# The last stage's six middle tiles: a loop on every engine, or the same instructions written out

**Profiler page.** How to read it: one execution, slowest core, us unless ns; L and a number is a source line. 1 busy time by engine, 2 the same in 40 slices (tenths; PEclk the granted TensorE clock), 3 DMA queues, 4 the chain that set the end, 5 groups by cost and what they waited for, 6 DMA issues and landing times.

```text
span 2052.3 us, 37446 instructions
## 1 busy us (share of the span) xinstructions
PE 1932.3 (94%) x15676; PEld 978.3 (48%) x15676; DVE 704.7 (34%) x1536; ACT 556.1 (27%) x1123; POOL 203.2 (10%) x184
## 2 busy tenths in 40 slices
PE   4899879999999999999998999999999999999977
PEld 2444543333333333333345566565756666575543
DVE  2677751121111121111224532433333233434323
ACT  1344312222222222222112233332423333242321
POOL 0233230000000000000001100000000000000000
PEclk8899979999999999999999999999999999999988
DMA  9644367999999999999882310000000000000000
GB/s 344 221 165 164 144 245 296 398 393 380 381 379 376 379 378 362 378 379 375 324 300 85 122 34 23 27 22 17 22 27 12 27 22 21 17 22 27 11 1 11
DMA packets 86255, 375.07 MB, mean 183 GB/s; under 512 B 7796, under 2 KB 25716, under 8 KB 53384
## 3 DMA queue, kind: packets, MB, share of 16 engines
q1 hardware_dynamic: 79368, 355.40, 45.2%
q0 software_dynamic: 6784, 18.09, 2.5%
HBM read 357.73 MB, written 16.45 MB: 182 GB/s over the span
## 4 chain that ended last, share of the span: by engine, by line
PE 87%; DVE 4%; issue 3%; ACT 2%; DMA 2%; POOL 1%; SPq 1%; DVEq 0%; POOLq 0%
PE ps L1379 38%; PE ps L1580 17%; PE ps L1562 16%; PE ps L1787 3%; PE ps L1570 2%; PE ps L1682 1%; PE ps L1588 1%; PE ps L1443 1%; ACT arena L710 1%; DMA arena<-in_x 1%; PE ps L1667 1%; POOL arena L558 1%; PE ps L1708 1%; PE ps L1389 1%; PE ps L1551 1%
## 5 line engine op out<-in xcount | busy, mean ns | idle before, releaser
L1379 PE MATMUL ps<-arena 128*128 128x512 f32 (+3 forms) x3120 | 893.6, 442 | 27.8 <-ACT arena L710 9.9
L1379 PEld LDWEIGHTS ps<-arena 128*128 128x128 f32 x3120 | 528.8, 193 | 356.1 <-issue 285.5
L1580 PE MATMUL ps<-arena 128*32 128x512 f32 x3072 | 373.6, 594 | 0.0
L1562 PE MATMUL ps<-arena 128*32 128x512 f32 x3072 | 364.0, 596 | 0.7 <-issue 0.6
L558 POOL TENSOR_TENSOR arena<-arena 128x1 f32<-128x1 f32 (+3 forms) x80 | 134.6, 1683 | 1031.0 <-DVE arena L948 556.8
L1176 DVE COPY arena<-ps 128x512 f32<-128x512 f32 x96 | 66.4, 691 | 482.6 <-PE ps L1580 482.6
L1562 PEld LDWEIGHTS ps<-arena 128*32 128x32 f32 x3072 | 109.4, 109 | 226.0 <-issue 226.0
L1580 PEld LDWEIGHTS ps<-arena 128*32 128x32 f32 x3072 | 100.3, 109 | 198.1 <-issue 195.7
L818 ACT ACTIVATE arena<-ps 128x512 f32<-128x512 f32 x96 | 57.3, 597 | 353.2 <-PE ps L1562 353.2
L848 ACT ACTIVATE arena<-ps,arena 128x257 f32<-128x257 f32 x128 | 60.6, 476 | 204.0 <-PE ps L1379 204.0
L1275 DVE TENSOR_REDUCE arena<-ps 128x1 f32<-128x257 f32 x128 | 54.2, 423 | 119.8 <-PE ps L1667 119.8
(11 more groups left out here) (199 smaller groups left out, 1336.8 us busy)
## 6 DMA issues: line engine op xcount, KB each, us to landing
arena<-in_w SPq DMA_DIRECT2D x64, 4096.0 KB, 13.7
arena<-in_ctxT SPq DMA_DIRECT2D x8, 2056.0 KB, 8.4
arena<-in_ctxT SPq DMA_DIRECT2D x32, 514.0 KB, 3.7
arena<-in_ctx SPq DMA_DIRECT2D x8, 2048.0 KB
xe_rows<-arena SPq DMA_DIRECT2D x8, 616.0 KB
arena<-in_b POOLq DMA_DIRECT2D x32, 154.0 KB, 7.3
y_rows<-arena POOLq DMA_DIRECT2D x32, 154.0 KB, 6.1
arena<-xe_rows SPq DMA_DIRECT2D x30, 154.0 KB
```

Source lines behind the costliest of these rows:

```text
L1379: ins = pe.matmul(dst, lhsT, rhs, start=(n == 0), stop=(n == len(pairs) - 1))
L1562: ins = pe.matmul(ps[q4[n], t, :], xeT[s][:, k, q4[t]], w1_sb[s][:, k, n * D:(n + 1) * D], start=(k == 0), stop=(k == KD - 1))
L1580: ins = pe.matmul(ps[q4[n], ST + t, :], hT[s][:, t, c, q4[n]], w2_sb[s][:, n * HB + c, :], start=(c == 0), stop=(c == HB - 1))
```

**Starting point.**

| | us |
|---|---|
| median of 3 runs (2052.76 to 2054.09) | 2053.24 |
| the profiled execution | 2053.86 |
| its span | 2052.3 |
| turns 1 to 6 of the last stage's loop, in the span | 1166.89 to 1872.24 |

**Task.**

```
x = x + _L0_attn_ref(_layernorm(x, axis=-1), ...)     # causal attention
x = x + _L0_ffn_ref(_layernorm(x, axis=-1), ...)      # 32 experts, top 2
x = x + _L1_xattn_ref(_layernorm(x, axis=-1), ctx_1024, ...)
x = x + _L1_attn_ref(_layernorm(x, axis=-1), ...)     # group norm, decayed attention, silu MLP
x = x + _L1_ffn_ref(_layernorm(x, axis=-1), ...)      # product with a matrix of frequencies
```

**Patch.** The loop of `phase_c` and that of SyncE become loops of the program that writes the kernel: six copies of the turn stand one behind another in each engine's program, with no branch and no register. The turn's instructions, their order and their waits are the same; tile numbers in waits and addresses are constants. `my.loop` and `my.leave` go, since `Steps` then counts on from turn to turn.

```diff
@@ phase_c
-            with eng.Fori(1, NT - 1) as i:
-                if my is not None:
-                    my.loop(i, per, 1)
+            for i in range(1, NT - 1):
                 interleave(PLAN_C, c=cross(i, True), t=tail(i - 1, one), h=head(i + 1))
-            if my is not None:
-                my.leave(NT - 1)
             if my is not None:
                 clear_two()
@@ SyncE
-            with sp.Fori(1, NT - 1) as i:
+            for i in range(1, NT - 1):
                 tile_c(i, True)
                 store(i - 1)
```

**Predicted.** TensorE, busy 94% of the span, was taken as the bound. Hole 16.63 plus clock falls 4.91 gave 21.5 us (21.6 by turn windows), other terms 0; from the 2053.24 median the forecast was 2031.6 us, range 2027.5 to 2040.

**Outcome.** The kernel now needs 1.2% less time.

The changed kernel takes 2028.24 us (median of 4 runs, 2027.15 to 2035.39) against 2053.0 beside it: ratio 0.9884, 95% interval 0.9863 to 0.9904. The forecast was 2031.6 in a range of 2027.5 to 2040. Two more sets of runs gave 2029.27 (ratio 0.9884, 0.9867 to 0.99) and 2035.99 (0.9914, 0.9892 to 0.9935); single runs of the three sets lie between 2027.15 and 2039.65, those of the kernel before beside them between 2048.53 and 2058.53.

A forecast was written before the change was run, and what follows sets the result against it.

The forecast's parts named there:

- (1) The hole: TensorE's 2.38 us idle after 8 of 32 score matmuls at five turn seams goes; 16.63 us saved.
- rival "slower": Written-out copies are not read fast enough, 24 dense stretches each waiting 2.38 us for code: 2089 us; chance 0.04.
- (2) The clock behind the hole: First output product runs at 0.68 to 0.70 clock in three of five seams; these falls go, 4.91 us saved.
- rival "half": Clock falls stay, or come at another gap of the turn: 4.9 us less gained, 2036.5 us; chance 0.07.
- (3) The sum: Over the six turns, 16.63 + 4.91 = 21.5 us saved; turn windows give 21.6 us.
- (4) Registers: Constant waits and addresses spare VectorE, ScalarE, GpSimd and SyncE instructions, but the gain lies under TensorE's work: 0.
- (5) VectorE: At the seam, VectorE's group sums (line 1237) end 1.5 us ahead of TensorE's need at line 1724: 0.
- (6) Code: Six copies' code read once instead of six times: 0 taken; upper bound 57 us of holes in 24 dense stretches.
- "no change": Branch is not the cause; the turn's top stalls on new code, and copies are new too: 2053.2 us; chance 0.04.
- (7) The last tile: Last tile, instructions unchanged, runs 21.6 us earlier with its own clock falls: 0 taken, +/- 4 us in the range.

The follow-up runs named there:

- two half kernels: Kernel before with only TensorE's six turns written out: 2035.33 us, ratio 0.9911; with only the four other engines' turns written out: 2052.25 us, ratio 0.9995.
- their half kernel: Kernel before with the turns of the four other engines written out and TensorE's loop kept: 2052.25 us, ratio 0.9995.

**Why the prediction was right.**

(1) The hole: 16.63 us expected. The seams now take 4.28 us, the exit's figure, so it is what was measured, and the reason given, TensorE's own control flow, holds by the two half kernels. The finer cause was open. It is not the branch itself but the reading of code behind it: the rival "slower" named that as a possibility, with the wrong outcome for the copies.

(2) The clock behind the hole: 4.91 us expected, and none of the six output products is slow any more. But the step took the falls as bound to the hole. In two of three profiles falls come back at the spectral product, 3.4 and 6.8 us. This is the rival "half", which I gave 0.07 and as all or nothing; it happens in part. The term was mis-sized: its 4.9 us came whole in one profile, to a third in another, and were more than eaten in the third. The range covered it.

(3) The sum: 21.5 us expected, 22.7 in the six turns of the first profile. The 1.1 us between them are in (4).

(4) Registers: 0 expected for the other engines, and their half kernel shows none. On TensorE itself, which the step left out, a written-out turn takes 113.77 us instead of 113.96, 1.1 us less in all, spread over stretches of thin matmuls. The kernel with TensorE alone written out has 113.77 too, and those with a loop on TensorE and no hole have 113.96, so it goes with TensorE's own constants.

(5) VectorE: 0 expected. Line 1720 waits for 1233 nowhere in the six turns. In the second turn VectorE is done at 1287.54 us, 1.5 us ahead of need, as expected:

```profile
1286.85 0.69 DVE L1233 TENSOR_REDUCE arena<-arena 128x16 f32<-128x512 f32 x1
```

```profile
1289.07 0.31 PE L1720 MATMUL ps<-arena 128*128 128x32 f32 x2
```

At the exit line 1720 still waits 0.64 us, as in the earlier trace rows.

(6) Code: 0 expected within 0 to 57 us. No idle by "issue" anywhere in the copies, so the slow rival falls, as does "no change". That the copies might need several times the packets was wrong: the loop had read its code again at each return, and somewhat more of it (10 packets where a copy has 7).

The Trainium skill (Runtime: NRT & Kernel Launch, Instruction fetch mechanics) says that a taken branch whose target is not in the current window of two blocks waits for a read of the target. The runs agree that a read is what is paid, by the place of the hole and the packets that come and go with it. They differ on the window, and there they decide: TensorE keeps a body of 1356 instructions (38 packets, no hole), which is five blocks and more. They also show that behind the branch the next block can be missing as well as the target's, so that 4 instructions more ahead of a loop decide over 17 us (2054.87 and 2037.68).

(7) The last tile: 0 within 4 us, and it came to 0.00 in the first profile, by chance, to 0.1 and -1.5 us in the other two.

What I had not priced is the scatter ahead of the turns, 4.1 us in the first profile. It brought that run, 2027.15, just under the low end of the range, and no step of mine foresaw that. Without it and with the falls of the other profiles the time is 2031 to 2038, around the forecast.

**What to carry to other kernels.**

Idle by "issue" at the same instruction of every turn, with the instruction queue moving more packets than the program's length asks for, was here the sign that a loop's body is read again at each return. Three ways removed the hole: to write the turns out, to shorten the body until it stays, or, cheapest, to move the loop's top a few instructions past the edge; the last leaves the body to be read again, and its waits cost 0.07 to 0.09 us each ahead of the loop. The one loop without that sign that was written out, the experts', gained nothing. A gain at full clock should be checked over several profiles: short idle gaps that remain, 0.69 us here, can take the clock's share back.

**What was not expected of the hardware.**

TensorE can idle by "issue" in straight code too. In the changed kernel's first profile it does so near 285 us, in code without a branch, while the transfer engines are busy all the time (the window's last two numbers: their share and GB/s):

```profile
282.82 1.11 PE L1375 MATMUL ps<-arena 1*128 1x257 f32 x3 [0.66 <-issue]
284.97 0.68 PE L1375 MATMUL ps<-arena 128*128 128x257 f32 x2 [1.04 <-issue]
```

```profile
280.00:285.00 5.00, 3.30 (x13) 1.76 (x11) 1.46 (x9) 0.00 (x0) 3.78 (x5) 1.00 1.01 423
```

Such waits, up to 1.2 us each, stand near this place in every profile but one, and differ from one to the next. The one without is that of the kernel before, with the same code there and the transfers as busy:

```profile
280.00:285.00 5.00, 5.00 (x32) 3.00 (x24) 3.98 (x20) 0.38 (x1) 3.78 (x5) 1.00 1.02 420
```

So busy transfers alone do not bring them, and they need not cost time: that profile reaches the turns 4.1 us later than the changed kernel's first. That it is code which comes late here is likely, not shown. In the expert stage with its loop written out, beside 0.96 of transfers, there was none. What tells the two places apart was not tried.
